# A decoder layer: the angle tables of self-attention made ahead of x, and the next context loaded in two pieces

### What is the reference?

```python
def _lrpe(t, theta, offset=0):
    n = t.shape[-2]
    idx = (jnp.arange(n) + offset).reshape(1, -1, 1).astype(theta.dtype)
    ang = theta * idx
    return jnp.concatenate([t * jnp.cos(ang), t * jnp.sin(ang)], axis=-1)
...
q = jax.nn.silu(x @ Wq)
k = jax.nn.silu(x @ Wk)
v = x @ Wv
...
q = _lrpe(q, theta)
k = _lrpe(k, theta)
energy = jnp.einsum('bhnd,bhmd->bhnm', q, k) * mask
out = jnp.einsum('bhnm,bhmd->bhnd', energy, v)
...
x = x + attention(layernorm(x), ...)
x = x + cross_attention(layernorm(x), ctx_1024, ...)
x = x + ffn(layernorm(x), ...)
```

### What does the change do?

Theta is loaded as four rows ahead of the weights and turned into columns by a transpose on TensorE. The angles are made once (before: for cosine and sine apiece) ahead of the statistics of x, their steps are spread between VectorE's other work, x is split ahead of the key weight on both engines, and the fourth weight's high part is made ahead of the sine. The first product of q and k waits for each weight by itself. In cross-attention the next context is loaded as two tiles of 125 rows and then, after the first head group of the batch, the other four; the transposes of tiles 0 and 2 wait for their piece.

```diff
@@ -155,6 +155,7 @@
         bias = own(0, 4 * N).bitcast(F32R).rearrange("h (c n) -> h c n", c=4)
         xpos_i, xpos, wr = own(4 * N, N).bitcast(I32), own(5 * N, N), own(6 * N, 2)
 
+        theta_rows = sq[0:NG, 0, 0, 0:P]
         psR = ps("psR", [P, 3, 512])
         psE = ps("psE", [P, HG, 512])
         psO = ps("psO", [P, 512])
@@ -241,10 +242,9 @@
                 sp.dma_start(w_raw[:, n % 2], (Wq, Wk, Wv, Wo)[n].rearrange("(k p) n -> p k n", p=P)).then_inc(w_in[n % 2], DMA)
 
             load_x(0)
+            sp.dma_start(theta_rows, theta.rearrange("h a e -> (h a e)").rearrange("(g p) -> g p", p=P)).then_inc(theta_in, DMA)
             load_weight(0)
             load_weight(1)
-            sp.dma_start(theta_c[:], theta.rearrange("h a e -> (h a e)").rearrange("(g p) -> p g", p=P),
-                         allow_slow_non_contiguous=True).then_inc(theta_in, DMA)
             sp.dma_start(g1_raw[:], G1.rearrange("(k p) n -> p k n", p=P)).then_inc(small_in, DMA)
             for r in range(HG):
                 sp.dma_start(g2_raw[HD * r:HD * (r + 1), :], G2).then_inc(small_in, DMA)
@@ -442,16 +442,16 @@
 
             u = uses(0)
             split_weight(0)
-            split_weight(1)
             turn_x(0, 0, u)
             turn_x(1, 0, u)
+            split_weight(1)
             split_weight(2)
             silu(0, 0, u)
             silu(1, 0, u)
-
-            act.wait_ge(table_step, 8)
+            split_weight(3)
+
+            act.wait_ge(table_step, 10)
             nc.scalar.activation(cs[:], angle[:], ACT.Sin).then_inc(table_sin, 1)
-            split_weight(3)
             silu(2, 0, u)
             copy_v(0, 0, u)
             silu(3, 0, u)
@@ -560,28 +560,36 @@
             def make_angles():
 
                 dve.wait_ge(const_made, 5)
-                dve.wait_ge(theta_in, DMA)
                 V.tensor_copy(pos[:], pos_i[:]).then_inc(table_step, 1)
-                dve.wait_ge(table_step, 1)
+                dve.wait_ge(table_step, 2)
+                V.tensor_copy(theta_c[:], psO[:, 0:NG]).then_inc(table_step, 1)
+                dve.wait_ge(table_step, 3)
                 for g in range(NG):
-                    for c in range(2):
-                        last = V.tensor_scalar(angle[:, c, g], pos[:], theta_c[:, g:g + 1], None, ALU.mult)
+                    last = V.tensor_scalar(angle[:, 1, g], pos[:], theta_c[:, g:g + 1], None, ALU.mult)
                 last.then_inc(table_step, 1)
-                dve.wait_ge(table_step, 2)
+
+            def make_turns():
+
+                dve.wait_ge(table_step, 4)
                 for c in range(2):
-                    last = V.tensor_scalar(turns[:, c], angle[:, c], 1 / two_pi, 0.25 if c == 0 else 0.0, ALU.mult, ALU.add)
+                    last = V.tensor_scalar(turns[:, c], angle[:, 1], 1 / two_pi, 0.25 if c == 0 else 0.0, ALU.mult, ALU.add)
                 last.then_inc(table_step, 1)
-                dve.wait_ge(table_step, 3)
+
+            def round_turns():
+                dve.wait_ge(table_step, 5)
                 V.tensor_scalar(turns[:], turns[:], MAGIC, -MAGIC, ALU.add, ALU.add).then_inc(table_step, 1)
 
-            def reduce_angles():
-
-                angle2, turns2 = (a[:].rearrange("p c g n -> p (c g n)") for a in (angle, turns))
-                for n, part in enumerate((high, middle, two_pi - high - middle)):
-                    dve.wait_ge(table_step, 4 + n)
-                    V.scalar_tensor_tensor(out=angle2, in0=turns2, scalar=-part, in1=angle2, op0=ALU.mult,
-                                           op1=ALU.add).then_inc(table_step, 1)
-                dve.wait_ge(table_step, 7)
+            def reduce_angles(n):
+
+                angle2, turns2 = (a[:].rearrange("p c g n -> p c (g n)") for a in (angle, turns))
+                part = (high, middle, two_pi - high - middle)[n]
+                before = angle2[:, 1].unsqueeze(1).broadcast_to([P, 2, NG * N]) if n == 0 else angle2
+                dve.wait_ge(table_step, 6 + n)
+                V.scalar_tensor_tensor(out=angle2, in0=turns2, scalar=-part, in1=before, op0=ALU.mult,
+                                       op1=ALU.add).then_inc(table_step, 1)
+
+            def clip_angles():
+                dve.wait_ge(table_step, 9)
                 LIMIT = 3.1415925
                 V.tensor_scalar(angle[:, 0], angle[:, 0], math.pi / 2, LIMIT, ALU.add, ALU.min)
                 V.tensor_scalar(angle[:, 1], angle[:, 1], -LIMIT, LIMIT, ALU.max, ALU.min).then_inc(table_step, 1)
@@ -652,16 +660,21 @@
                                            op0=ALU.mult, op1=ALU.subtract).then_inc(bias_step, 1)
 
             u = uses(0)
+            make_angles()
             statistics(0)
             mean_and_variance(0)
+            make_turns()
             normalise(0)
+            round_turns()
             split_weight(0)
-            split_weight(1)
             turn_x(0, 0)
             turn_x(1, 0)
-            make_angles()
+            split_weight(1)
+            reduce_angles(0)
+            reduce_angles(1)
             split_weight(2)
-            reduce_angles()
+            reduce_angles(2)
+            clip_angles()
             split_gate_rows()
             dve.wait_ge(table_sin, 1)
             dve.wait_ge(const_made, CONSTS)
@@ -711,6 +724,8 @@
                     taken(pe, "X0", u)
                     taken(pe, "X1", u)
                 for w in range(2):
+                    if g == 0 and isinstance(b, int) and b == 0:
+                        pe.wait_ge(w_split_lo, w + 1)
                     last = products(nc, out[:, w * N:(w + 1) * N],
                                     lambda i, k: (w_hi, w_lo)[i][:, w, k, g * P:(g + 1) * P],
                                     lambda i, k: (xT_hi, xT_lo)[i][:, k, :], range(KT))
@@ -798,9 +813,10 @@
 
             pe.wait_ge(const_made, CONSTS)
             u = uses(0)
+            pe.wait_ge(theta_in, DMA)
+            M.transpose(psO[:, 0:NG], theta_rows, ident[0:NG, 0:NG]).then_inc(table_step, 1)
             transpose_x(0, 0, u)
             transpose_x(1, 0, u)
-            pe.wait_ge(w_split_lo, 2)
             for g in range(3):
                 project_qk(g, 0, u)
             pe.wait_ge(w_split_lo, 3)
@@ -1233,6 +1249,7 @@
     SEG = S // 2 + 1
     OVER = 2 * SEG - S
     NB = NK // 2
+    C_FIRST = 2
     PARTS = 3 * HD
     ROW_SHIFT = PARTS
     ROW_BIAS = PARTS + HG
@@ -1576,10 +1593,15 @@
                     nc.gpsimd.tensor_tensor(p_sum[:], before, tile, ALU.add).then_inc(p_summed, 1)
                 pool.wait_ge(p_summed, SUMS * (n + 1))
 
-            def load_context(b):
-
-                wait_count(pool, pv_done, NB * NG * (b - 1))
-                pool.dma_start(cv[:, b % 2], ctx_rows[b].rearrange("(a p) d -> p a d", p=KB)).then_inc(c_in, DMA)
+            def load_context(b, piece):
+
+                if piece == 0:
+                    wait_count(pool, pv_done, NB * NG * (b - 1))
+                else:
+                    pool.wait_ge(c_in, DMA * (2 * b - 1))
+                tiles = (slice(0, C_FIRST), slice(C_FIRST, NK))[piece]
+                pool.dma_start(cv[:, b % 2, tiles],
+                               ctx_rows[b].rearrange("(a p) d -> p a d", p=KB)[:, tiles]).then_inc(c_in, DMA)
 
             def load_freed():
 
@@ -1617,7 +1639,7 @@
             sa_finish(B - 1)
             rstd(1)
             pool.wait_ge(sa.stored, DMA * B)
-            load_context(1)
+            load_context(1, 0)
             for b in range(B):
                 for s in range(NG):
                     if (b, s) != (0, 0):
@@ -1633,8 +1655,10 @@
                         sum_keys(b, s)
                     if b + 1 < B:
                         clear_shift(b, s)
+                    if s == 0 and b + 1 < B:
+                        load_context(b + 1, 1)
                     if s == NG - 1 and b + 2 < B:
-                        load_context(b + 2)
+                        load_context(b + 2, 0)
             ffn_prepare, ffn_rest = ffn_gpsimd(pool)
             ffn_prepare(0)
             split_heads(B - 1, NG - 1)
@@ -1923,8 +1947,8 @@
                     right = lambda i, k: (cT_hi, cT_lo)[i][:, k, lo:lo + SEG]
                 elif what[0] == "r":
                     t = int(what[1])
-                    if t == 0:
-                        wait_count(pe, c_in, DMA * b)
+                    if b >= 1 and t in (0, C_FIRST):
+                        pe.wait_ge(c_in, DMA * (2 * b - (t == 0)))
                     for k in range(KT):
                         last = M.transpose(out[:, k * KB:(k + 1) * KB], cv[:, b % 2, t, k * P:(k + 1) * P], ident[0:KB, 0:KB])
                     last.then_inc(full[r], 1)
```

### Where does the old version spend its time?

One profiled execution on the slowest core, in us unless ns is written; L12 is line 12 of the kernel. 1 busy time (PEld: TensorE's weight loads), 2 busy tenths in 40 slices (PEclk: granted clock), 3 DMA queues, 4 the chain that ended last, 5 costly groups with the idle time before them and its releaser, 6 DMA issues.

```text
span 1242.6 us, 25127 instructions
## 1 busy us (share of the span) xinstructions
PE 1169.6 (94%) x9482; PEld 901.8 (73%) x9482; DVE 813.6 (65%) x1497; ACT 589.3 (47%) x967; POOL 526.6 (42%) x436
## 2 busy tenths in 40 slices
PE   5899999998689999999999999999999988899996
PEld 4688888886577878878778788878878766444443
DVE  7767666667256666656666565665656588688883
ACT  3332223325135445435445444454444567588785
POOL 3021111116116575665666665665765331343340
PEclk9999999999799999999999999999999999999999
DMA  6222223425704254253343344353342576122121
GB/s 190 81 82 84 87 92 113 144 81 172 178 24 115 51 144 108 63 138 90 71 129 93 85 130 106 74 135 85 97 121 59 168 229 191 43 76 68 59 68 43
DMA packets 75659, 129.45 MB, mean 104 GB/s; under 512 B 18764, under 2 KB 35276, under 8 KB 75547
## 3 DMA queue, kind: packets, MB, share of 16 engines
q1 hardware_dynamic: 63267, 104.28, 30.2%
q0 software_dynamic: 12304, 23.96, 6.2%
HBM read 68.96 MB, written 11.22 MB: 65 GB/s over the span
## 4 chain that ended last, share of the span: by engine, by line
PE 81%; DVE 8%; DMA 5%; ACT 2%; SPq 2%; issue 2%; ACTq 0%; DVEq 0%; POOL 0%
PE xa_psR L1986 27%; PE sa_psR L61 14%; PE xa_psM L2019 7%; PE xa_psO L2043 7%; PE xa_psS L2000 6%; PE xa_psM L1170 4%; PE xa_psO L1188 4%; PE sa_psE L738 4%; DMA xa_k<-xa_k_st 3%; PE xa_psS L1170 2%; DVE xa_m_part L1804 2%; DVE sa_et L509 1%; PE sa_psO L755 1%; PE xa_psO L2053 1%; DMA xa_q<-xa_q_st 1%
## 5 line engine op out<-in xcount | busy, mean ns | idle before, releaser
L1804 DVE TENSOR_REDUCE xa_m_part<-xa_psM 112x1 f32<-112x376 f32 x512 | 266.6, 545 | 238.3 <-PE xa_psM L2019 236.0
L1708 ACT ACTIVATE space<-xa_psS 125x448 f32<-125x448 f32 x384 | 208.3, 544 | 178.0 <-PE xa_psS L2000 173.1
L1576 POOL TENSOR_TENSOR xa_sum_space<-xa_sum_space,space 125x896 f32<-125x896 f32 x112 | 238.2, 2127 | 96.2 <-ACT space L1708 91.8
L2019 PE MATMUL xa_psM<-xa_k,xa_q 104*112 104x376 f32 x512 | 161.7, 354 | 20.8 <-DMA xa_q<-xa_q_st 11.8
L2000 PE MATMUL xa_psS<-xa_q,xa_k 104*125 104x224 f32 x768 | 146.7, 273 | 2.0 <-ACT space L1708 2.0
L2000 PEld LDWEIGHTS xa_psS<-xa_q,xa_k 104*125 104x125 f32 x768 | 138.2, 188 | 5.4 <-ACT space L1708 3.2
L2019 PEld LDWEIGHTS xa_psM<-xa_k,xa_q 104*112 104x112 f32 x512 | 87.3, 176 | 41.4 <-issue 15.0
L1559 POOL TENSOR_SCALAR xa_oT_hi<-xa_o_f 128x224 fp32r<-128x224 f32 x32 | 25.3, 792 | 169.3 <-DVE xa_o_f L1820 169.3
L2043 PE MATMUL xa_psO<-space,cv 125*32 125x224 f32 x1536 | 94.7, 359 | 0.9 <-ACT space L1708 0.9
L1986 PE MATMUL xa_psR<-xa_cT_hi,w_lo 128*128 128x376 f32 x256 | 91.7, 358 | 0.0
L1986 PE MATMUL xa_psR<-xa_cT_lo,w_hi 128*128 128x376 f32 x256 | 87.1, 340 | 0.0
(11 more groups left out here) (216 smaller groups left out, 2655.6 us busy)
## 6 DMA issues: line engine op xcount, KB each, us to landing
xa_k<-xa_k_st SPq DMA_DIRECT2D x378, 94.0 KB, 2.2
xa_q<-xa_q_st SPq DMA_DIRECT2D x192, 56.0 KB, 2.0
cv<-in_ctx_dram POOLq DMA_DIRECT2D x7, 1500.0 KB, 23.1
cv<-in_L_ffn_w_gate_dram SPq DMA_DIRECT2D x14, 512.0 KB, 4.8
cv<-in_L_ffn_w_down_dram SPq DMA_DIRECT2D x10, 512.0 KB, 7.1
cv<-in_L_ffn_w_up_dram SPq DMA_DIRECT2D x9, 512.0 KB, 6.1
sa_x_raw<-in_x_dram SPq DMA_DIRECT2D x8, 448.0 KB, 7.6
sa_rows<-in_x_dram SPq DMA_DIRECT2D x8, 448.0 KB, 3.9
```

Of the source, the lines that this page charges most:

```text
L1576: nc.gpsimd.tensor_tensor(p_sum[:], before, tile, ALU.add).then_inc(p_summed, 1)
L1708: nc.scalar.activation(pT[:, (s + i) % 2, j], psS[0:KB, (HG * i + j) % EXP_BANKS, 0:2 * N], ACT.Exp).then_inc(exp_done, 1)
L1804: V.tensor_reduce(m_part[:, t, jj, seg:seg + 1], psM[0:T, seg, 0:SEG], AX.X, ALU.max).then_inc(mx_read, 1)
L2019: M.matmul(psM[0:T, seg, 0:SEG], q4[0:ROWS, g, jj, t * T:(t + 1) * T], k4[0:ROWS, g % 2, jj, seg * SEG:(seg + 1) * SEG], start=True, stop= ...
```

### How fast was the old version?

| | |
|---|---|
| median of 3 runs | 1247.12 us |
| the profiled execution | 1244.26 us, its span 1242.6 us |
| granted TensorE clock | 0.984 |
| busy: TensorE / VectorE / ScalarE / GpSimd | 94% / 65% / 47% / 42% |
| chain that ended last | TensorE 81%, VectorE 8%, DMA 5%, ScalarE 2% |

### What was predicted before the run?

TensorE was taken to stand idle for one late input at two places, self-attention's begin and cross-attention's first q. Gains of 5.5 + 8 = 13.5 us off 1247.1 gave 1234 us, range 1227 to 1241.

### Did it help?

New time over old: 0.9847, so faster.

The kernel with the change takes 1224.59 us (median of 4 runs, 1222.01 to 1232.12), the kernel before 1246.88 us beside it. The ratio of the two is 0.9847, with a 95% interval of 0.9822 to 0.9873. Timed again later, beside the kernel before on one chip, it took 1227.62 us against 1248.02 us, a ratio of 0.9833 (0.9812 to 0.9854). The profiled executions differ by 22.2 us: spans of 1242.6 and 1220.4 us.

A forecast was written before the change was run, and what follows sets the result against it.

The forecast's parts named there:

- The step that failed: Cross-attention, later batches: TensorE was said to have no gap to win, so no gain was counted there.
- The begin: Start of self-attention: TensorE idles for the late sine table; self-attention was to begin 5 to 6 us earlier.
- The sine: Begin of self-attention, ScalarE: the sine, at 32.32 us before, was worked out at about 27 us.
- the third silu: Begin of self-attention, ScalarE: taken after the sine and the fourth weight's split before; forecast at about 31 us.
- the 24 products of the last value projection: Begin of self-attention, TensorE: forecast to run at full clock in about 4 us instead of 5.90.
- That nothing behind takes the gain back: Behind the begin of self-attention: nothing was said to have slack to take back the 5 to 6 us.
- The price that was forecast: Begin of self-attention: angles wait for theta and a transpose, so normalising x slips by 2 to 3 us.
- That the fourth weight's split kept the third silu: Begin of self-attention, ScalarE: the split stood behind the sine (1.70 us) and the third silu came only then.
- The first q: Cross-attention: first rows of q took 13.31 us beside 1500 KB of context; expected 6 to 9 us earlier.
- a little clock: Cross-attention around the first q: a small clock gain for TensorE, at 0.57 before; no size given.
- The way to slower that was named: Cross-attention: second piece lands 4 us late in each of 7 batches, ending near 1262 us; slower had chance 0.03.

### Why the gain was larger than forecast

**The main cause.** The small transfers that pack q and k no longer share their time with a whole context load of 1500 KB. The rows of q that TensorE waits for first land 5.04 us after their issue instead of 13.31, and of the packed keys sent between 380 and 950 us none takes more than 3.91 us, where before 24 took more than 4 and the longest 10.06. With all contexts in pieces and the old begin the kernel takes 15.8 us less. The whole change gains 22.3 us by the medians (1246.88 to 1224.59 us), from three places, each of which was run alone: the begin of self-attention (6.7 us), the first context of cross-attention in two pieces (8.5 us), and the six later contexts in two pieces (5.2 us). The forecast was 1234 us, 13.5 us less than before, with a range of 1227 to 1241. The median lies 2.4 us under that range; the ratio of 0.9847 puts the time at 1228.0 us of the 1247.12 that the forecast started from, inside it.

**The step that failed.** The forecast said that in later batches TensorE has no gap, so that nothing is won there; no row that it used shows those batches. The gaps were in the second head groups: in batch 2 a packed key took 9.43 us to land instead of 2.2, because the whole context had been sent 11.5 us before it and was in flight for 23.5 us. TensorE waited, and worked at a clock of 0.73 in the stretch around it. With the later contexts alone in pieces these waits fell from 4.9 us on products and 7.0 us on weight loads to nothing and 0.4 us, and the kernel took 5.2 us less. In the change it is the gap between the pieces that helps: the first has landed when the keys go, and the second is sent behind them. Two rows of the profile before had shown the place: a share of 3% of the chain for the transfers of the packed keys, and waits for them on nine products and weight loads.

**The begin: right in size, half right in its reasons.** 5 to 6 us were forecast; the first energies start 5.93 us earlier, and the begin alone gave 6.7 us by the medians. The sine was forecast at about 27 us, the third silu at about 31 and the 24 products of the last value projection at about 4 us; they came at 28.29 and 31.29 us and took 4.37 us. That nothing behind takes the gain back was not so in the one trace of the begin alone: 2.7 of its 5.6 us are left behind the first q, a loss within what executions differ by at that place (up to 4.1 us). The tables ahead of x are the larger part: with them behind x again the first energies come 4.4 us later. With the key weight split ahead of x again they come 2.5 us later, not because of the sine but because TensorE's products now run almost without a gap up to the last value projection (0.2 us idle, before 3.1). The parts overlap and do not add up. The price that was forecast, x normalised 2 to 3 us later, was real (10.00 us instead of 7.66) and cost nothing, since VectorE's next work, the query weight's split, could not begin before ScalarE's, which ends near 11.9 us; with x early VectorE stood idle for 3.24 us. Part of that room is a price which the forecast had left out: with theta ahead of it the query weight lands at 9.9 us instead of 8.0. That the fourth weight's split kept the third silu was mostly wrong: the split moved back behind the sine costs 0.6 us, since that silu waits for VectorE's first rotation in any case. Turning theta on TensorE gains no more than 0.4 us over loading columns from the same place in the queue.

**The first q: right.** 6 to 9 us and a little clock were forecast. q lands 14.6 us earlier in the traces (340.07 to 325.52 us), 8.6 us of it beyond the begin, and at the end of the first head group the lead beyond the begin is 10.1 us. That is one trace; in the seven profiled kernels with the same cross-attention the lead is 5.7 to 10.2 us. Which bytes are in the way is shown by the run that sends no context byte until TensorE has finished its first maxima: the rest of that wait (2.9 us in the change) vanishes. On the DMA engines the Trainium skill ("DMA: Bandwidth & Descriptors", section "Issuing engines are not separate DMA queues") says that transfers issued from different engines run on the same 16 DMA engines and interleave. The traces agree: q took 13.31 us beside 1500 KB of context on the other queue, 5.04 us beside 500 KB.

**The way to slower that was named.** It was a second piece that lands too late, 4 us in each of 7 batches. It was close: 1000 KB take 12.0 us in the median, and in batch 0 the third tile waited 0.7 us for them and 0.86 us of the lead were lost. With one tile in the first piece instead of two the wait came in all 7 batches, 37.9 us in total (5.4 us each), and the kernel took 1276.47 us, some 52 us more than the change. So the price was of the right kind and too small.

**What stays open.** Sending the first context later gains 8.5 us over the change beside it, of which its waits for q and for the context explain 4.3. The clock can explain most of the rest: by the traces of seven kernels with the same cross-attention, the stretch from 320 to 365 us ran at a clock of 0.96 in three, with a lead of 10.0 to 10.2 us, and at 0.85 to 0.89 in four, with 5.7 to 7.1 us; the change itself was once in either group. The run that sends the context later had a granted clock of 0.990 to 0.993 in its five executions, the change beside it 0.987 to 0.990. The same link stands in the times of one kernel: in 25 executions of the kernel before, 1238.44 to 1251.43 us, each thousandth of the granted clock goes with some 1.1 us (an estimate from a straight line through them). By that, the change's mean clock, 0.988 against 0.981 where the two were timed again, goes with about 8 us of its gain, where the forecast had said a little. But a wait can lower the clock as well as a clock stretch the time, and no run held the clock fixed, so what share is the clock's own is not shown.

### What carries over to other kernels?

A large load on one queue is paid by the small transfers that are awaited next, in every turn of the loop: look for the longest landing of each small transfer in every batch, not for its median in one, before you say that a busy TensorE has nothing to win. Cut such a load so that the small transfers fall between its pieces, or send it behind the last one that is awaited, and check that each piece still has a margin ahead of its first use: here 8.2 and 12.0 us for 500 and 1000 KB fitted, and 14.9 us for 1250 KB cost 30 us over no change at all. Do not trust the lead at one place of one trace: here it differed by up to 4.5 us between kernels that are alike there. At a kernel's begin find the engine that stands idle for the first load, and put into that time whatever does not need it.

### What did the runs show of the hardware?

The same angle products took 0.46 us each before (8 in 3.71 us) and 0.27 us each after (4 in 1.07 us). Before, GpSimd was busy with the gate weights for 3.58 of the 3.90 us around them; after, it was idle. A busy GpSimd by itself is not the reason: with the angles made behind x again the 4 products took 1.14 us, 0.29 us each, and GpSimd worked on the gate weights all that time:

```profile
15.86 1.14 DVE L568 TENSOR_SCALAR space<-sa_pos,sa_theta_c 128x224 f32<-128x224 f32 x4
```
```profile
15.86:17.00 1.14, 1.14 (x6) 1.14 (x7) 1.14 (x4) 0.00 (x0) 1.14 (x3) 1.00 0.50 163
```

What made them slower before stays open. The gate weights in turn became slower: their four subtractions, now beside VectorE's reduction steps and a weight's split, took 6.71 us, before, beside the angle products, 1.80. GpSimd's timeline of the kernel after:

```profile
21.07 6.71 POOL L341 TENSOR_TENSOR sa_g<-sa_g_raw,sa_g 128x128 fp32r<-128x128 f32 x4
```

and of the kernel before:

```profile
18.57 1.80 POOL L341 TENSOR_TENSOR sa_g<-sa_g_raw,sa_g 128x128 fp32r<-128x128 f32 x4
```

The Trainium skill ("SBUF — State Buffer", section "Who interferes with whom") says that VectorE's work with two inputs in SBUF gets in the way of GpSimd's reads. The slower subtractions agree with it: the first three end 0.32 us after a two-input VectorE instruction each (22.30 after 21.98, 24.77 after 24.45, 26.97 after 26.65 us). No run here took that work away from beside them.

TensorE's clock has two levels, 1.2 and 2.4 GHz, granted shares of 0.50 and 1.00; a fraction of a stretch such as 0.57 is a mean of the two. In the kernel before, the share is 0.50 from 36.30 to 39.60 us and 1.00 from 39.70 to 42.20 us. In the change run again, the stretch from 340 to 346 us has TensorE busy for 3.61 of 6 us, and the next one runs at 0.57 of the clock. A wait of a few microseconds was thus followed by products at the lower level, but not each one was: in the first profile of the change TensorE was busy for 9.07 of 12 us around the first q, and that stretch and the next, from 328 to 334 us, have a clock of 1.00.
